# Attention steps of an audio tower: one ScalarE eviction for distances and densities, and new instruction lists

## The chip, the cores and the metric

The kernel runs on one core of one Trainium2 chip. The metric is device time in microseconds of one execution. TensorE does the matmuls into PSUM; VectorE and ScalarE take the results out and do the element work; GpSimd does the small bookkeeping of the routing and the indirect DMAs; SyncE issues the plain DMAs. Each engine works through its own list in order and meets the others at semaphores.

## The reference

64 clips of 125 x 128 features are padded, cut into 16 x 16 patches (64 tokens per clip, 4096 in all), embedded into 256 channels and normalised. Then one attention layer with 16 heads of 16 channels over the 64 tokens of a clip, with a hyperbolic distance in place of the scaled product, and a mixture of four experts with the best two per token:

```python
diff_sq = jnp.maximum(q_norm_sq + k_norm_sq - 2.0 * qk, 0.0)
denom = jnp.maximum((1.0 - q_norm_sq) * (1.0 - k_norm_sq), 1e-06)
cosh_arg = jnp.maximum(1.0 + 2.0 * diff_sq / denom, 1.0)
distance = jnp.where(cosh_arg > 1.0, jnp.arccosh(...), 0.0)
attn = jax.nn.softmax(-distance, axis=-1)
...
h = jax.nn.silu(xf @ w1[e]) * (xf @ w3[e])      # per expert, fp32
out = sum over the two chosen experts of gate * (h @ w2[e])
```

With D = diff_sq and N = denom, exp(-arccosh(1 + 2D/N)) is N / (sqrt(D) + sqrt(D + N)) squared, so an unnormalised weight needs only D, N, two square roots, a logarithm and an exponential with factor -2.

## The kernel before, in words

The program has two phases in one set of engine lists. In the first, the tokens go through in 16 pairs of tiles (`PAIRS`, 256 tokens each; u = 0 or 1 is the tile of 128 tokens). The step function of each engine, called by `walk`, is a software pipeline written out by hand: in step i it handles pair e = i + 2 (embedding), f = i + 1 (normalising, q, k, v), a = i (distances, roots) and b = i - 1 (probabilities, values, output, routing). Steps 3 to 12 are a hardware loop of two steps per turn, the others stand alone; the last step, for pair 15, is a handwritten list in which the first blocks of the expert phase are already mixed in. The order on each engine is the order of the calls in its `step`.

Per pair and tile u the part at issue is this. `turn_qk` (TensorE, L528) transposes the q and k rows with their extra rows (`aug`) into the PSUM banks D + 2u and D + 2u + 1; it waits for `aug{u}_ready`, set by `complements` on VectorE, for `data{u}_ready`, set by `copy_qk` on ScalarE, and for the banks to be read. Four factors per tile come out of these banks: `tq` twice (`q_factors`, ScalarE), and `tk` once: `k_factors(a, 0)` on ScalarE (L1346) and `k_factors(a, 1)` on VectorE (L946). `distances` (TensorE, L541) is 64 small matmuls in 32-row tiles into all four D banks, with distances D and densities N side by side in runs of 64. ScalarE's `distances` (L1307) takes out D with Relu; then VectorE's `densities` (L852) takes out N with the lower bound 1e-6. The banks are shared, so `distances(a, 1)` on TensorE waits for both evictions of u = 0. `add_density` (L864) forms D + N; `root_a` and `root_b` (ScalarE, L1316, L1320) are the two square roots; `add_roots` (L870) adds them; `logarithm` and `exponential` (ScalarE, one step later for u = 1) follow; `probabilities` (VectorE, L877) multiply by N; `values` (TensorE, L580) uses them.

ScalarE switches its table twice per step: to Sqrt (L1412) before the roots and to the logarithm's and exponential's set (L1444) before these. `keep_warm` (L639) is a matmul of the identity with constants whose result nobody reads. `router` (L623) is followed on VectorE by `logits` (L952), `routing` and, once `exponents` are there, `gates` (L1005 to L1015). `embed_stats` ends VectorE's step.

Of the kernel before, what the change touches and what calls it, by code (L numbers as in the profile page):

```python
# [181 lines left out]
def both_phases(nc, patches, w_tok, vecs, w_qkv, w_o, w_r, consts, w13, w2, out, rows, shared):  # L182
    with ExitStack() as ctx:
# [28 lines left out]
        dist = sb("dist", [128, 2, 1024])  # L212
        den = sb("den", [128, 2, 1024])
# [125 lines left out]
        def both_data(u):  # L339
# [6 lines left out]
            tk0_ready tk1_ready tq0_ready tq1_ready ty0_ready ty1_ready d_done dist_ready den_ready dsum_ready  # L346
# [138 lines left out]
        def _(pe):  # L485
# [33 lines left out]
            def project_v(p):  # L519

                wait(pe, S["hnT_ready"], p.n + 1)
                for u in range(2):
                    for c in range(KC):
                        mm = pe.matmul(PS[:, FRONT, u * DM:(u + 1) * DM], hnT[:, u, c, :], wqkv[:, c, 2 * DM:3 * DM],  # L524
                                       start=(c == 0), stop=(c == KC - 1))
                mm.then_inc(S["v_done"], 1)

            def turn_qk(p, u):  # L528
# [4 lines left out]
                wait(pe, S["den_ready"], 2 * p.n)  # L533
# [7 lines left out]
            def distances(p, u):  # L541
# [6 lines left out]
                if u == 1:  # L548
                    wait(pe, S["dist_ready"], 2 * p.n + 1)
                    wait(pe, S["den_ready"], 2 * p.n + 1)  # L550
# [90 lines left out]
            def step(i, par):  # L641
# [54 lines left out]
            def expert_hidden(b, c):  # L696
                n = FCH * b.i + c
                if b.first:
                    pe.wait_ge(S["dist_ready"], 2 * PAIRS)
                    pe.wait_ge(S["den_ready"], 2 * PAIRS)  # L700
# [94 lines left out]
        def _(dve):  # L795
# [56 lines left out]
            def densities(p, u):  # L852

                wait(dve, S["dist_ready"], 2 * p.n + u + 1)
                wait(dve, S["w_ready"], 2 * p.n - 1 + u)
                dve.tensor_scalar(den[:, u, :].rearrange("p (n q) -> p n q", n=HEADS),
                                  PS[:, D:D + 4, :].rearrange("p r (m a q) -> p (r m) a q", a=2, q=64)[:, :, 1, :],
                                  1e-6, None, ALU.max).then_inc(S["den_ready"], 1)
# [13 lines left out]
            def probabilities(p, u):  # L872
# [4 lines left out]
                dve.tensor_tensor(prob[:, u, :], dist[:, u, :], den[:, u, :], ALU.mult).then_inc(S["w_ready"], 1)  # L877
# [140 lines left out]
            def step(i, par):  # L1018
                e, f, a, b = At(i, par, 2), At(i, par, 1), At(i, par, 0), At(i, par, -1)
                if a.here:  # L1020
                    norms(a, 0)
                    k_factors(a, 1)
                    complements(a, 0)
                if b.here:
                    probabilities(b, 0)
                    probabilities(b, 1)
                if f.here:
                    scale_embed_gain(f)
                    scale_embed(f)
                if b.here:  # L1030
                    normalise(b)
                if f.here:
                    hidden_stats(f)
                if a.here:
                    densities(a, 0)
# [6 lines left out]
                if a.here:  # L1042
                    densities(a, 1)
                if b.here:
                    normalise_rows(b)
                if a.here:
                    add_density(a, 1)
# [748 lines left out]
```

## Time and profile before

| | |
|---|---|
| median of 3 runs | 1087.51 us (1086.26 to 1087.88) |
| the profiled execution | 1085.41 us, span 1083.5 us |
| ScalarE, VectorE, GpSimd busy | 698.8, 753.9, 300.1 us |
| attention phase | about the first 450 us of the span |

A timeline gives start and duration of an instruction, or of a merged run of them, the line, the operation, the tiles written and read, and in brackets how long the engine stood idle before it and who released it. Starts on one engine can come a little before the end of the instruction before, since they are pipelined.

### The profile page before, as it was taken

Reading aid. Unit: us, or ns where it says so; the run is one execution under the profiler, and the core shown is the slowest. Engines: PE = TensorE matmul, PEld = TensorE weight load, DVE = VectorE, ACT = ScalarE, POOL = GpSimd, SP = SyncE. Lnnn points to the kernel's source line nnn. Section 1 sums busy time; section 2 is a strip of 40 time slices with the busy share of each in tenths; the row PEclk is TensorE's granted clock in tenths of the full one; section 3 lists DMA queues with packets and bytes.
Section 4 is the critical chain, followed back from the end, with each engine's and each line's share of the span. In section 5 each row is a group of like instructions: output and inputs, shape, how many; then the busy total and the mean of one; then the engine's idle time right before and its main releaser. Section 6 shows DMA issues by size and latency. Waiting matters only on the chain.

```text
span 1083.5 us, 28834 instructions
## 1 busy us (share of the span) xinstructions
PE 1020.5 (94%) x9426; PEld 847.7 (78%) x9426; DVE 753.9 (70%) x1737; ACT 698.8 (64%) x1241; POOL 300.1 (28%) x503
## 2 busy tenths in 40 slices
PE   5899999999999998799999999999999999999995
PEld 3566666666666666588888888888888889999995
DVE  3578788787878888665656666556566566888882
ACT  3677777777777777754355555555555556777772
POOL 0003333323232353242322210222112222231322
PEclk8899999999999998799999999999999999999998
DMA  2001111111111124140464544555454545777741
GB/s 94 23 31 50 51 61 49 49 49 49 49 49 49 49 67 172 41 141 6 127 187 109 140 118 121 122 122 129 121 125 109 138 118 129 212 205 200 210 106 20
DMA packets 80969, 108.20 MB, mean 100 GB/s; under 512 B 8832, under 2 KB 53632, under 8 KB 80896
## 3 DMA queue, kind: packets, MB, share of 16 engines
q1 hardware_dynamic: 67744, 89.44, 27.2%
q0 software_dynamic: 13152, 17.83, 9.1%
q8 instruction: 40, 0.66, 0.3%
q14 instruction: 33, 0.27, 0.1%
HBM read 78.59 MB, written 24.45 MB: 95 GB/s over the span
## 4 chain that ended last, share of the span: by engine, by line
PE 76%; DVE 8%; ACT 7%; issue 6%; DMA 0%; POOL 0%; DVEq 0%; ACTq 0%; SPq 0%; POOLq 0%
PE PS L709 34%; PE PS L726 18%; PE PS L515 5%; PE PS L556 4%; ACT tq L1353 3%; PE PS L605 3%; PE PS L524 3%; PE PS L639 2%; DVE prob L877 2%; PE PS L692 1%; PE PS L596 1%; PE PS L623 1%; DVE dist L870 1%; PE PS L496 1%; ACT hnT L1377 1%
## 5 line engine op out<-in xcount | busy, mean ns | idle before, releaser
L709 PE MATMUL PS<-xh,wah 128*128 128x512 f32 (+1 forms) x704 | 248.4, 353 | 2.4 <-ACT wah L1452 1.4
L709 PE MATMUL PS<-xl,wah 128*128 128x512 f32 (+1 forms) x704 | 245.4, 349 | 0.0
L709 PE MATMUL PS<-xh,wal 128*128 128x512 f32 (+1 forms) x704 | 244.3, 347 | 0.0
L1102 DVE TENSOR_TENSOR hid<-PS,act 128x512 f32<-128x512 f32 (+1 forms) x176 | 102.3, 582 | 172.1 <-ACT act L1490 135.0
L1708 POOL DMA_INDIRECT result<-oy,tok x70 | 121.6, 1737 | 344.4 <-DVE oy L1094 319.9
L1452 ACT ACTIVATE wah<-wa 128x512 fp32r<-128x512 f32 x160 | 101.0, 631 | 95.8 <-PE PS L709 89.8
L726 PE MATMUL PS<-wbh,hh 128*128 128x256 f32 x560 | 159.4, 285 | 2.2 <-DVE oy L1094 2.1
L1490 ACT ACTIVATE act<-PS 128x512 f32<-128x512 f32 (+1 forms) x176 | 89.6, 509 | 110.0 <-PE PS L709 105.6
L726 PE MATMUL PS<-wbh,hl 128*128 128x256 f32 x560 | 158.6, 283 | 0.0
L726 PE MATMUL PS<-wbl,hh 128*128 128x256 f32 x560 | 158.6, 283 | 0.0
L709 PEld LDWEIGHTS PS<-xh,wah 128*128 128x128 f32 x704 | 134.3, 191 | 16.8 <-issue 1.7
L709 PEld LDWEIGHTS PS<-xh,wal 128*128 128x128 f32 x704 | 133.8, 190 | 17.2
L709 PEld LDWEIGHTS PS<-xl,wah 128*128 128x128 f32 x704 | 134.3, 191 | 12.6
L1066 DVE TENSOR_TENSOR wal<-wa,wah 128x512 fp32r<-128x512 f32 x160 | 110.5, 690 | 20.2 <-ACT wah L1452 18.9
L1452 ACT ACTIVATE hh<-hid 128x512 fp32r<-128x512 f32 (+1 forms) x176 | 95.3, 541 | 39.6 <-DVE hid L1102 33.4
L1066 DVE TENSOR_TENSOR hl<-hid,hh 128x512 fp32r<-128x512 f32 (+1 forms) x176 | 102.2, 580 | 16.7 <-ACT hh L1452 13.9
L726 PEld LDWEIGHTS PS<-wbh,hh 128*128 128x128 f32 x560 | 107.1, 191 | 7.8 <-issue 4.0
L726 PEld LDWEIGHTS PS<-wbl,hh 128*128 128x128 f32 x560 | 107.1, 191 | 3.8
L726 PEld LDWEIGHTS PS<-wbh,hl 128*128 128x128 f32 x560 | 107.1, 191 | 0.0
L639 PE MATMUL PS<-K 128*128 128x512 f32 x182 | 94.5, 644 | 0.0
L1655 POOL TENSOR_TENSOR t<-mask 128x2 f32<-128x2 f32 x16 | 3.2, 198 | 286.1 <-DVE mask L986 286.1
L556 PE MATMUL PS<-tq,tk 32*64 32x128 f32 x2048 | 45.2, 310 | 23.9 <-ACT tk L1346 21.3
(191 smaller groups left out, 1791.1 us busy)
## 6 DMA issues: line engine op xcount, KB each, us to landing
wa<-in_w SPq DMA_DIRECT2D x160, 256.0 KB, 3.4
wb<-in_w SPq DMA_DIRECT2D x160, 128.0 KB, 3.0
xg<-rows SPq DMA_DIRECT2D x13, 528.0 KB, 3.8
pt<-in_patches SPq DMA_DIRECT2D x16, 256.0 KB, 2.7
held<-h SPq DMA_DIRECT2D x16, 256.0 KB, 2.3
result<-x SPq DMA_DIRECT2D x16, 256.0 KB, 2.2
xg<-rows SPq DMA_DIRECT2D x9, 264.0 KB, 2.8
rows<-pad SPq DMA_DIRECT2D x4, 528.0 KB, 4.4
```

Source lines behind the costliest of these rows:

```text
L515: mm = pe.matmul(PS[:, TURN[u], :], hnT[:, u, c, :], wqkv[:, c, 0:2 * DM], start=(c == 0), stop=(c == KC - 1))
L524: mm = pe.matmul(PS[:, FRONT, u * DM:(u + 1) * DM], hnT[:, u, c, :], wqkv[:, c, 2 * DM:3 * DM], start=(c == 0), stop=(c == KC - 1))
L556: mm = pe.matmul(PS[64 * c:64 * c + 64, D + r, m * 128:(m + 1) * 128], tk[row, u, m, 64 * c:64 * c + 64], tq[row, u, 2 * m + c, :, :].rear ...
L605: mm = pe.matmul(PS[:, BACK, u * DM:(u + 1) * DM], at[:, g, u, :, :].rearrange("p c q -> p (c q)"), wo[:, g, :], start=(g == 0), stop=(g = ...
L639: pe.matmul(PS[:, bank, :], k("ident"), K[:, 0:512], start=True, stop=True)
L709: mm = pe.matmul(PS[:, bank + c % 2, 0:b.width], a[:, c, w, m, :], x[b.par][:, m, 0:b.width], start=(m == 0 and t == 0), stop=(m == KC - 1 ...
L726: mm = pe.matmul(PS[:, O + r // b.per, col * DM:(col + 1) * DM], a[:, c % 4, r * 128:(r + 1) * 128], w[:, c, :], start=(c == 0 and t == 0 ...
L1066: dve.tensor_tensor(dst, src, hi.bitcast(F32), ALU.subtract).then_inc(S[ready], 1)
L1102: dve.tensor_tensor(hid[:, c % 2, 0:b.width], PS[:, H3 + c % 2, 0:b.width], act1[:, c % 2, 0:b.width], ALU.mult).then_inc(S["hid_ready"], 1)
L1452: act.activation(dst, src, ACT.Copy).then_inc(S[ready], 1)
L1490: act.activation(act1[:, c % 2, 0:b.width], PS[:, H1 + c % 2, 0:b.width], ACT.Silu)\
L1708: pool.indirect_dma_start(out[:, :], bass.IndirectOffsetOnAxis(ap=tok[b.par][:, t, :], axis=0), oy[:, t, :], None, compute_op=ALU.add).the ...
```

## The change

The distance and density buffers become one tile `both`, of which `dist` and `den` are views, and ScalarE takes both halves out of PSUM in one activation with Relu. `densities` on VectorE is gone, and with it the semaphore `den_ready` and its waits on TensorE. The lower bound of 1e-6 is applied in VectorE's sum and in its product, as the first operation of a three-operand instruction. `k_factors` leaves ScalarE; VectorE does both. The lists of all three engines' steps are put in a new order.

```diff
-        dist = sb("dist", [128, 2, 1024])
-        den = sb("den", [128, 2, 1024])
+        both = sb("both", [128, 2, 2, 1024])
+        dist, den = both[:, :, 0, :], both[:, :, 1, :]
@@ VectorE
-            def densities(p, u):
...
-                wait(dve, S["den_ready"], 2 * p.n + u + 1)
-                dve.tensor_tensor(dsum[:, u, :], dist[:, u, :], den[:, u, :], ALU.add).then_inc(S["dsum_ready"], 1)
+                dve.scalar_tensor_tensor(dsum[:, u, :], den[:, u, :], 1e-6, dist[:, u, :], ALU.max, ALU.add)\
+                   .then_inc(S["dsum_ready"], 1)
...
-                dve.tensor_tensor(prob[:, u, :], dist[:, u, :], den[:, u, :], ALU.mult).then_inc(S["w_ready"], 1)
+                dve.scalar_tensor_tensor(prob[:, u, :], den[:, u, :], 1e-6, dist[:, u, :], ALU.max, ALU.mult)\
+                   .then_inc(S["w_ready"], 1)
@@ ScalarE
-                act.activation(dist[:, u, :].rearrange("p (n q) -> p n q", n=HEADS),
-                               PS[:, D:D + 4, :].rearrange("p r (m a q) -> p (r m) a q", a=2, q=64)[:, :, 0, :],
+                act.activation(both[:, u, :, :].rearrange("p a (n q) -> p n a q", n=HEADS),
+                               PS[:, D:D + 4, :].rearrange("p r (m a q) -> p (r m) a q", a=2, q=64),
                                ACT.Relu).then_inc(S["dist_ready"], 1)
@@ TensorE, step
-                    output(b)
                 if a.here:
                     distances(a, 1)
+                if b.here:
+                    output(b)
```

The steps of the other two engines, before and after, with the pair in brackets:

```
VectorE before: norms(a,0) k_factors(a,1) complements(a,0) probabilities(b,0) probabilities(b,1)
  scale_embed_gain(f) scale_embed(f) normalise(b) hidden_stats(f) densities(a,0) add_density(a,0)
  normalise_hidden(f) residual(b) residual_stats(b) densities(a,1) normalise_rows(b) add_density(a,1)
  add_roots(a,0) norms(f,1) logits(b) routing(b) complements(f,1) add_roots(a,1) gates(b) embed_stats(e)
VectorE after:  norms(a,0) complements(a,0) probabilities(b,0) probabilities(b,1) k_factors(a,0)
  k_factors(a,1) normalise(b) scale_embed_gain(f) scale_embed(f) hidden_stats(f) add_density(a,0)
  normalise_hidden(f) residual(b) residual_stats(b) add_density(a,1) normalise_rows(b) add_roots(a,0)
  norms(f,1) logits(b) routing(b) add_roots(a,1) gates(b) complements(f,1) embed_stats(e)
ScalarE before: copy_qk(a,0) squares(a,0) logarithm(b,1) exponential(b,0) tq(a,1,y) exponential(b,1)
  [Sqrt table] deviation(f) tq(a,0,q) tq(a,0,y) tq(a,1,q) k_factors(a,0) distances(a,0) copy_values(b)
  deviation(f) root_b(a,0) distances(a,1) copy_hidden(f) deviation(b) root_a(a,0) squares(f,1) copy_qk(f,1)
  copy_rows(b) copy_v(f) root_a(a,1) root_b(a,1) [Ln and Exp table] logarithm(a,0) exponents(b) copy_ranks(b)
ScalarE after:  squares(a,0) logarithm(b,1) exponential(b,0) exponential(b,1) copy_qk(a,0) tq(a,1,q)
  tq(a,0,q) tq(a,1,y) tq(a,0,y) [Sqrt table] deviation(f) distances(a,0) copy_values(b) deviation(f)
  distances(a,1) root_a(a,0) copy_hidden(f) root_b(a,0) deviation(b) copy_qk(f,1) root_b(a,1) copy_rows(b)
  squares(f,1) copy_v(f) root_a(a,1) [Ln and Exp table] exponents(b) logarithm(a,0) copy_ranks(b)
```

In the handwritten last step only `densities` is dropped and `k_factors(a, 0)` and `(a, 1)` stand behind the probabilities on VectorE; the rest of its order stays.

## Rows read from the trace of the kernel before

**Rows 1.** The page, part 1: busy time, share of the span, instructions.

```profile
PE 1020.5 (94%) x9426; PEld 847.7 (78%) x9426; DVE 753.9 (70%) x1737; ACT 698.8 (64%) x1241; POOL 300.1 (28%) x503
```

**Rows 2.** TensorE's timeline of one step: start us, us, engine, line, operation.

```profile
222.74 2.01 PE L556 MATMUL PS<-tq,tk 32*64 32x128 f32 x64 [1.24 <-ACT tk L1346]
...
231.31 1.99 PE L515 MATMUL PS<-wqkv,hnT 128*128 128x512 f32 x4 [0.15 <-ACT hnT L1377]
...
237.01 0.95 PE L623 MATMUL PS<-wr,xnT 128*128 128x4 f32 x8
...
240.86 1.07 PE L538 MATMUL PS<-K,aug 128*128 128x128 f32 x8
...
245.20 1.04 PE L538 MATMUL PS<-K,aug 128*128 128x128 f32 x8
246.19 2.15 PE L580 MATMUL PS<-v,prob 64*64 64x17 f32 x128
249.58 1.76 PE L556 MATMUL PS<-tq,tk 32*64 32x128 f32 x64 [1.23 <-ACT tk L1346]
```

**Rows 3.** TensorE's timeline, an earlier step.

```profile
169.57 1.34 PE L556 MATMUL PS<-tq,tk 32*64 32x128 f32 x64 [1.22 <-ACT tk L1346]
...
177.24 1.99 PE L515 MATMUL PS<-wqkv,hnT 128*128 128x512 f32 x4 [0.15 <-ACT hnT L1377]
...
195.52 2.01 PE L556 MATMUL PS<-tq,tk 32*64 32x128 f32 x64 [1.24 <-ACT tk L1346]
```

**Rows 4.** Windows, TensorE: stretch, length, busy (x), granted clock, DMA share, GB/s.

```profile
222.50:223.00 0.50, 0.26 (x9) 0.63 0.00 0
...
226.00:226.50 0.50, 0.50 (x2) 0.96 0.00 0
```

**Rows 5.** Groups by line and form, 50 to 400 us: busy us, mean ns.

```profile
L864 DVE TENSOR_TENSOR dsum<-dist,den 128x1024 f32<-128x1024 f32 x26 | 31.8, 1222 | 1.4
L856 DVE TENSOR_SCALAR den<-PS 128x1024 f32<-128x1024 f32 x26 | 31.7, 1220 | 16.3 <-ACT dist L1310 15.8
...
L1310 ACT ACTIVATE dist<-PS 128x1024 f32<-128x1024 f32 x26 | 26.6, 1023 | 29.6 <-PE PS L556 29.4
...
L836 DVE SCALAR_TENSOR_TENSOR h<-yg,rs,vec 128x256 f32<-128x256 f32 x26 | 11.3, 477 | 0.0
...
L946 DVE COPY tk<-PS 128x512 f32<-128x512 f32 x13 | 8.8, 680 | 0.0
...
L1346 ACT ACTIVATE tk<-PS 128x512 f32<-128x512 f32 x13 | 7.8, 602 | 0.0
```

**Rows 6.** ScalarE's timeline before the start at 222.74.

```profile
218.79 1.28 ACT L1412 ACT_TABLE_LOAD   x1
...
220.28 1.82 ACT L1353 ACTIVATE tq<-PS,K 128x512 f32<-128x512 f32 x3
221.99 0.60 ACT L1346 ACTIVATE tk<-PS 128x512 f32<-128x512 f32 x1
```

**Rows 7.** VectorE's timeline behind the router of rows 2.

```profile
238.00 0.17 DVE L952 TENSOR_TENSOR lg<-PS,rbias 128x8 f32<-128x8 f32 x1 [1.74 <-PE PS L623]
...
239.93 0.24 DVE L940 TENSOR_SCALAR aug<-aug 128x32 f32<-128x32 f32 x1
...
241.21 0.16 DVE L1005 TENSOR_TENSOR mg<-ex,mask 128x8 f32<-128x8 f32 x1
...
242.37 0.76 DVE L809 BATCH_NORM_STATS2 st<-PS 128x6 f32<-128x256 f32 x2
```

**Rows 8.** TensorE's timeline: starts of other steps, and the step of pair 14.

```profile
61.85 1.76 PE L556 MATMUL PS<-tq,tk 32*64 32x128 f32 x64 [1.44 <-ACT tk L1346]
...
411.35 1.29 PE L556 MATMUL PS<-tq,tk 32*64 32x128 f32 x64 [1.35 <-ACT tk L1346]
...
427.74 0.60 PE L632 MATMUL PS<-mask,K 128*128 128x8 f32 x2 [1.84 <-DVE mask L986]
...
428.62 1.95 PE L538 MATMUL PS<-K,aug 128*128 128x128 f32 x8
```

More of the change, by code:

```diff
@@ L521, in project_v @@
                 wait(pe, S["hnT_ready"], p.n + 1)
+                if isinstance(p.n, int) and p.n == 0:
+                    pe.wait_ge(S["const_in"], 16 * 4)
                 for u in range(2):
@@ L1026, in step @@
                     probabilities(b, 1)
+                if a.here:
+                    k_factors(a, 0)
+                    k_factors(a, 1)
+                if b.here:
+                    normalise(b)
                 if f.here:
@@ L1042, in step @@
                 if a.here:
-                    densities(a, 1)
+                    add_density(a, 1)
                 if b.here:
@@ L1050, in step @@
                     norms(f, 1)
-                if isinstance(i, int) and i == PAIRS - 3:
-                    pick_star()
                 if b.here:
+                    if isinstance(i, int) and i == PAIRS - 3:
+                        pick_star()
                     logits(b)
                     routing(b)
-                if f.here:
-                    complements(f, 1)
                 if a.here:
@@ L1061, in step @@
                     gates(b)
+                if f.here:
+                    complements(f, 1)
                 if e.here:
@@ L1210, in _ @@
             probabilities(b, 1)
+            k_factors(a, 0)
+            k_factors(a, 1)
             normalise(b)
@@ L1407, in step @@
                     exponential(b, 0)
+                    exponential(b, 1)
                 if a.here:
+                    copy_qk(a, 0)
+                    q_factors(a, 1, "row_q", 0, "tq1_ready")
+                    q_factors(a, 0, "row_q", 0, "tq0_ready")
                     q_factors(a, 1, "row_y", 1, "ty1_ready")
-                if b.here:
-                    exponential(b, 1)
+                    q_factors(a, 0, "row_y", 1, "ty0_ready")
                 act.preload_act_table(ACT.Sqrt)
@@ L1415, in step @@
                 if a.here:
-                    q_factors(a, 0, "row_q", 0, "tq0_ready")
-                    q_factors(a, 0, "row_y", 1, "ty0_ready")
-                    q_factors(a, 1, "row_q", 0, "tq1_ready")
-                    k_factors(a, 0)
                     distances(a, 0)
@@ L1425, in step @@
                 if a.here:
-                    root_b(a, 0)
                     distances(a, 1)
+                    root_a(a, 0)
                 if f.here:
                     copy_hidden(f)
+                if a.here:
+                    root_b(a, 0)
                 if b.here:
                     deviation(mv3, sd3, b, "eps_ln", "mv3_ready", "sd3_ready", "rs3_ready")
+                if f.here:
+                    copy_qk(f, 1)
                 if a.here:
-                    root_a(a, 0)
-                if f.here:
-                    squares(f, 1)
-                    copy_qk(f, 1)
+                    root_b(a, 1)
                 if b.here:
@@ L1442, in step @@
                     root_a(a, 1)
-                    root_b(a, 1)
                 act.preload_act_table_set("natural_log_exp_and_others")
+                if b.here:
+                    exponents(b)
                 if a.here:
@@ L1530, in _ @@
             q_factors(a, 1, "row_q", 0, "tq1_ready")
-            k_factors(a, 0)
             split_x(B0, 0)
```

27 lines of the change are left out of this document (2 added, 25 removed).

## The prediction

> **What bounds the kernel now.** I read the engines' shares of the page first [rows 1]: TensorE is busy in 94% of the span, so only a shorter TensorE schedule shortens the kernel. The second view was TensorE's timeline over one attention step [rows 2], because the edits lie in the steps alone; the expert stage behind them keeps its instructions. I count a step from T, the start of `distances(a, 0)`. From 222.74 to 249.58 it takes 26.84 us: T to the first `project_qk` 8.57, from there to the router 5.70, router to `turn_qk(f, 1)` 3.85, on to `turn_qk(f, 0)` 4.34, and on to the next T 4.38. Just before T, TensorE has stood idle for 1.2 us, with `tk` of ScalarE named as releaser. TensorE finishes `values` (2.15) and waits for the last factor.
>
> The third view was the same timeline of a neighbouring step [rows 3] beside the granted clock [rows 4]. In rows 2 the matmuls at T take 2.01 us instead of 1.34 and 1.21 because the granted clock falls right behind the idle stretch, from 1.00 (2.4 GHz) to 0.50 (1.2 GHz), and is back about 3.5 us later. Where it stays up, T to `project_qk` takes 7.67 (169.57 to 177.24), and the step 25.95. The low clock thus costs 0.90 us per step in which it comes. Starts of `distances(a, 0)` run from 61.85 to 411.35 over 13 steps [rows 8]: 26.88 each, so most are slow-clock steps.
>
> **The single operations.** ScalarE's eviction of 1024 elements takes 1.023 us, its copy of 512 takes 0.602 [rows 5], so 1024 more cost 0.84 on the line through both: about 1.87 us for the joint eviction. Bounds: 1.68, the slope of 0.82 ns alone over 2048 elements with no fixed cost, and 2.05, twice the present row. I take 1.87, as both rows read the same memory with the same engine. For the same 1024 elements from PSUM VectorE takes 1.220 and ScalarE 1.023 [rows 5]. The Trainium skill, "ScalarE: Activation LUTs", Rules for kernel authors, would send maximum and relu to VectorE, not ScalarE, which speaks against this edit; the trace does not bear that out for fp32 from PSUM. The same page, What ACT_TABLE_LOAD costs, gives 186 ns plus 0.833 ns per element, so 1.89 for 2048 as an estimate; by it the step would be 0.04 us longer than by the rows.
>
> VectorE loses both `densities`, 2 x 1.22 [rows 5]. It gains `k_factors(a, 0)`, 0.68, and its four add or multiply passes become three-operand ones. Such an operation takes 0.477 for 256 elements; the line through the copy of 512 (0.680) and the sum of 1024 (1.222) gives 0.41 there, so I add 0.07: 1.29 each. Bounds: 1.22, no surcharge, and 1.91, four times the row of 256 [rows 5]; of the four only `add_density(a, 0)` lies on the head's path below, where the upper bound would add 0.6 a step, 1093 in all. Sum per step on VectorE: -2.44 + 0.68 + 4 x 0.07 = -1.5 us; on ScalarE: 2 x 0.85 - 0.60 = +1.1. Neither engine is the bound by its sum. What counts is the order.
>
> **The tail of a step (`turn_qk(f, 0)` to T), shorter.** All of `probabilities` now comes earlier, as `exponential(b, 1)` no longer stands behind a factor and the copy of q and k. VectorE makes both `tk` (2 x 0.68) right behind the transposes, beside `values`. ScalarE has three `tq` left, which wait for the transposes: transposes 1.04 + hand-over 0.05 + 1.82 for three + hand-over 0.15 (the `tk` copy ends at 222.59, TensorE starts at 222.74) = 3.06 [rows 2, 6]. TensorE itself needs 0.99 to `values` and some 2.1 for it: the same. So T comes 3.06 behind `turn_qk(f, 0)`, not 4.38: -1.32. The copy of q and k now stands behind both exponentials, and `turn_qk(f, 0)` waits for it; by the order of ScalarE's list it ends some 1.5 us before it is wanted, hidden behind the `keep_warm` matmuls. If that cover was gone, each 0.1 lost there would show in full.
>
> **The head (T to `project_qk`).** The Sqrt table load, which stood before the `tq`, now stands behind them. From its start to the next operation after `deviation` takes 1.49 [rows 6], so `distances(a, 0)` on ScalarE begins at T - 0.13 + 1.49 = T + 1.36, though TensorE is ready at T + 1.2. Queued behind the load are the deviation that VectorE's `scale_embed` needs, and the eviction. Then: eviction 1.87, hand-over 0.2 (the 0.15 at 222.74 and one more semaphore, an estimate), `distances(a, 1)` 1.21 (it now stands before `output`), hand-over 0.1, second eviction to the next start 1.77, `root_a(a, 0)` 0.95 (1024 elements like the eviction, start to start), `copy_hidden` 0.60 and 0.05: T + 8.1. The parallel path, deviation - scale - statistics - `add_density` - `normalise_hidden` on VectorE, brings `hn` at T + 6.6 and TensorE's transposes and one warming matmul end at T + 8.15. I take 8.15. That is -0.42 against the slow-clock step and +0.48 against the full-clock one. I expect the clock to stay up here, because the idle stretch ahead of T is gone.
>
> **The middle (router to `turn_qk(f, 1)`), longer.** `complements(f, 1)`, which releases these transposes, moves from before `add_roots(a, 1)` to behind `gates(b)`. The logits start at 238.00, routing is over at 239.93 (1.93); complement and `add_roots` fill 1.28 up to 241.21, 1.13 without the complement; `gates` take 1.16; then the complement 0.24 and the hand-over 0.06: 4.52 [rows 7]. The logits start 0.99 behind the router, so 5.51 from router to transposes, not 3.85: +1.66. TensorE has `embed` and `ranks` to run there, some 3.9 us, then idles about 1.6 us where it idled none. Behind that wait stand the transposes, `keep_warm` and `values`: the whole rest of the step.
>
> **Sum of a step.** 8.15 + 5.70 + 5.51 + 4.34 + 3.06 = 26.76 us, against 26.88 on average: 13 x -0.12 = -1.6. The steps ahead of the first T counted here lose the gap of 1.44 [rows 8] in front of 61.85: -1.3 after 0.1 for the longer evictions. In step PAIRS - 2 there is no `embed` to cover and `turn_qk(f, 1)` waits from ranks on: TensorE idles there already for 1.84 ahead of `ranks`, which start 0.9 before the transposes at 428.62 [rows 8]; these move to 4.5 behind the logits, some 1.8 later, of which the shorter tail returns 0.9: +0.9. The handwritten tail behind it has `densities` gone from in front of the last rows and one copy less on ScalarE, against two longer evictions: -0.2. Total -2.2 us. The profiled run took 1085.41 (span 1083.5), so 1083.2 by its own time; it lay 2.1 below the median of 1087.51. On the median: 1085.3.
>
> **Rivals.** (1) The low clock goes and the head is as short as in rows 3 (7.7), because `hn` and not ScalarE sets it: 26.3 per step, 13 x -0.6 and the rest: 1079. For it: in rows 3 that length was reached. Against: two longer evictions stand in series there. (2) Slower: the low clock moves to the new idle stretch before `turn_qk(f, 1)`. There the transposes take 1.95 instead of 1.07 us when it comes [rows 8], and the `keep_warm` matmuls behind double too; with as long a low stretch as that behind 222.74, about 1.7 us are lost a time. One step with it uses up most of the forecast gain, three make it 1090, and if all had it, 1107. For it: in step PAIRS - 2 an idle stretch of 1.8 us did this. Against: there only the router lay before it, here `embed` and `keep_warm` at full width lie on both sides. (3) The eviction costs as much as two, 2.05: two in the head, +0.36 a step, 1090. (4) The clock still falls at T, since `values` and `distances` use small tiles: 8.15 + 0.9 in the head, partly absorbed, +0.5 a step: 1092. (5) The lists shift nothing because some third wait holds the period: 1087.5; against it, the gap at T stands in every step shown and its releaser is removed from its place.
>
> **How the numbers follow.** What a measurement of this kernel can tell from no change is about 0.2%, 2.2 us. The forecast (waits traded one for one) gets 0.50, and its value lies just at that border: half of it faster, half within. Rival 1: 0.15, faster. Rival 2: 0.13, of it 0.10 slower and 0.03 within. Rival 3: 0.09, slower. Rival 4: 0.10, of it 0.08 slower and 0.02 within. Rival 5: 0.03, within. Faster 0.25 + 0.15 = 0.40; within 0.25 + 0.03 + 0.02 + 0.03 = 0.33; slower 0.10 + 0.09 + 0.08 = 0.27. The range takes in rival 1 at 1079, rivals 3 and 4, the upper bound of the three-operand pass, and the first few steps of rival 2: up to 1094. The likeliest case alone spans 1082 to 1089.
>
> **What would show it.** Right: no idle stretch before `distances(a, 0)`; PEclk at 1.00 behind it; a wait of 1.5 us on `aug` in front of `turn_qk(f, 1)`, with T-to-T near 26.8; the joint eviction at 1.87; the three-operand passes at 1.29. What would make the prediction wrong: a shorter or longer chain behind the logits, since it counts in every step; PEclk of 0.5 under `keep_warm`, `tq` later than `values`, or a wait on `aug` or data before `turn_qk(f, 0)`.

## The result, and the profile after

The changed kernel takes 1090.97 us (median; 1088.64 to 1094.86), the kernel before 1087.51 beside it: a ratio of 1.0032, 95% interval 1.0021 to 1.0042, so slower by 0.3%. The forecast was 1085.3, with 0.27 for slower. The profiled execution spans 1089.4 us, 5.9 more than before.

The page, part 1, TensorE's row, and the two instruction queues of part 3 (queue: packets, MB, share of 16 engines), to which I come back:

```profile
PE 1010.9 (93%) x9426; PEld 839.2 (77%) x9426; DVE 731.2 (67%) x1721; ACT 717.7 (66%) x1225; POOL 304.2 (28%) x503
...
q8 instruction: 40, 0.66, 0.3%
q14 instruction: 33, 0.27, 0.1%
```

Against [rows 1] TensorE is busy 9.6 us less, VectorE 22.7 less, ScalarE 18.9 more, and the span is longer. TensorE's timeline of the step that answers to [rows 2]:

```profile
225.09 1.36 PE L556 MATMUL PS<-tq,tk 32*64 32x128 f32 x64
...
228.64 1.20 PE L556 MATMUL PS<-tq,tk 32*64 32x128 f32 x64 [0.64 <-ACT both L1301]
...
233.23 1.98 PE L515 MATMUL PS<-wqkv,hnT 128*128 128x512 f32 x4
...
238.94 0.95 PE L623 MATMUL PS<-wr,xnT 128*128 128x4 f32 x8
...
244.38 1.09 PE L539 MATMUL PS<-K,aug 128*128 128x128 f32 x8 [1.45 <-DVE aug L933]
...
248.74 1.04 PE L539 MATMUL PS<-K,aug 128*128 128x128 f32 x8
249.71 2.12 PE L580 MATMUL PS<-v,prob 64*64 64x17 f32 x128
251.95 1.35 PE L556 MATMUL PS<-tq,tk 32*64 32x128 f32 x64
```

The idle stretch ahead of T is gone. The new one is 1.45 us ahead of `turn_qk(f, 1)`, on `aug`. The five parts of the step are 8.14, 5.71, 5.44, 4.36 and 3.21 us, 26.86 in all; the forecast had 8.15, 5.70, 5.51, 4.34 and 3.06. The clock holds. A window of the kernel after (length, then busy us and count of TensorE's matmuls, its weight loads, VectorE, ScalarE and GpSimd; the last three figures are granted clock, DMA share, GB/s); from 150 to 200 and from 350 to 400 the granted clock is 1.00 too:

```profile
250.00:300.00 50.00, 45.44 (x670) 32.55 (x664) 38.78 (x113) 41.97 (x57) 17.18 (x37) 1.00 0.15 53
```

The groups of the eviction, the sum and the product (mean ns of one behind the busy time), 50 to 400 us:

```profile
L1301 ACT ACTIVATE both<-PS 128x2048 f32<-128x2048 f32 x26 | 48.8, 1877 | 5.3 <-PE PS L556 4.3
...
L855 DVE SCALAR_TENSOR_TENSOR dsum<-both 128x1024 f32<-128x1024 f32 x26 | 31.1, 1197 | 0.0
L869 DVE SCALAR_TENSOR_TENSOR prob<-both 128x1024 f32<-128x1024 f32 x26 | 30.6, 1220 | 0.3 <-ACT both L1346 0.3
```

So the eviction costs 1.877, and the third operand costs nothing [rows 5]. Where do the 5.9 us come from? The starts of `distances(a, 0)`, by pair, cut both spans into stretches. "Forecast" adds the terms of the prediction to the span before:

| stretch | before | forecast after | after |
|---|---|---|---|
| start to T of pair 1 | 61.85 | 60.55 | 62.27 |
| T of pair 1 to T of pair 13, 12 steps | 323.62 | 321.1 | 323.62 |
| T of pair 13 to T of pair 14 | 25.88 | 26.76 | 28.75 |
| T of pair 14 to T of pair 15 | 25.81 | 26.7 | 28.74 |
| T of pair 15 to the end | 646.3 | 646.1 | 646.0 |

Nearly all of the loss against before, 5.8 us, lies in the two steps of pairs 13 and 14. TensorE's timeline there:

```profile
410.63 1.82 PE L580 MATMUL PS<-v,prob 64*64 64x17 f32 x111
414.23 0.46 PE L580 MATMUL PS<-v,prob 64*64 64x17 f32 x17 [1.78 <-issue]
414.64 1.39 PE L556 MATMUL PS<-tq,tk 32*64 32x128 f32 x64
...
416.83 1.91 PE L639 MATMUL PS<-K 128*128 128x512 f32 x2
418.67 1.24 PE L556 MATMUL PS<-tq,tk 32*64 32x128 f32 x38
421.17 0.68 PE L556 MATMUL PS<-tq,tk 32*64 32x128 f32 x26 [1.26 <-issue]
...
425.28 1.98 PE L515 MATMUL PS<-wqkv,hnT 128*128 128x512 f32 x4 [0.21 <-ACT hnT L1361]
```

TensorE stops twice in the middle of a run of small matmuls, where nothing in the program makes it wait ("issue"). Windows of these microseconds, and SyncE's timeline just ahead of them:

```profile
413.00:415.00 2.00, 0.77 (x42) 0.74 (x50) 0.27 (x1) 1.18 (x2) 1.39 (x3) 1.00 0.96 340
415.00:417.00 2.00, 2.00 (x62) 1.80 (x46) 1.86 (x6) 0.77 (x1) 1.70 (x2) 0.76 1.01 382
417.00:419.00 2.00, 2.00 (x19) 0.50 (x25) 1.81 (x7) 1.72 (x3) 0.04 (x1) 0.50 1.06 385
```

```profile
407.28 1.93 SPq L176 DMA_DIRECT2D wa<-in_w  x4
...
410.95 2.90 SPq L176 DMA_DIRECT2D wa<-in_w  x4
414.03 4.29 SPq L179 DMA_DIRECT2D wb<-in_w  x8
```

From 407 to 421 the DMA engines are full with the expert weights (I call this the burst). The first stop ends at 414.23; behind it the clock falls from 1.00 (2.4 GHz) to 0.50 (1.2 GHz), and T to `project_qk` takes 10.64 us (425.28 - 414.64) instead of 8.14. The kernel before has the same burst at nearly the same distance from T (its `wa` loads are issued from 403.80, its T is 411.35 [rows 8]), with a DMA share near 1.0 from 404 to 418, and no such stop in it. Windows of the kernel before there:

```profile
408.00:410.00 2.00, 1.99 (x129) 1.89 (x128) 1.60 (x4) 1.99 (x4) 1.16 (x2) 1.00 1.06 375
...
416.00:418.00 2.00, 2.00 (x71) 1.50 (x70) 1.96 (x5) 1.38 (x2) 0.00 (x0) 1.00 1.03 371
```

### The profile page after: what moved, and what is told of

The parts are those of the page before. It is cut to its first block, busy times and chain, and to the rows that moved or that the text cites. A ratio compares the mean times of both kernels' runs of the same rounds, so it can differ in the third digit from the quotient of the medians.

```text
span 1089.4 us, 28700 instructions
## 1 busy us (share of the span) xinstructions
PE 1010.9 (93%) x9426; PEld 839.2 (77%) x9426; DVE 731.2 (67%) x1721; ACT 717.7 (66%) x1225; POOL 304.2 (28%) x503
## 3 DMA queue, kind: packets, MB, share of 16 engines
q1 hardware_dynamic: 67744, 89.44, 26.7%
## 4 chain that ended last, share of the span: by engine, by line
PE 80%; ACT 7%; DVE 6%; issue 6%; DMA 0%; POOL 0%; SPq 0%; DVEq 0%; ACTq 0%; POOLq 0%
PE PS L709 34%; PE PS L726 18%; PE PS L515 6%; PE PS L639 5%; PE PS L556 4%; ACT both L1301 3%; PE PS L539 3%; PE PS L580 3%; PE PS L526 3%; PE PS L693 1%; PE PS L623 1%; ACT both L1307 1%; ACT hnT L1361 1%; PE PS L614 1%; PE PS L496 1%
## 5 line engine op out<-in xcount | busy, mean ns | idle before, releaser
L639 PE MATMUL PS<-K 128*128 128x512 f32 x182 | 88.4, 608 | 0.0
L1638 POOL TENSOR_TENSOR t<-mask 128x2 f32<-128x2 f32 x16 | 6.3, 396 | 284.3 <-DVE mask L979 284.3
L1301 ACT ACTIVATE both<-PS 128x2048 f32<-128x2048 f32 x32 | 60.0, 1877 | 13.3 <-PE PS L556 12.4
```

What stands on the lines that cost most here:

```text
L639: pe.matmul(PS[:, bank, :], k("ident"), K[:, 0:512], start=True, stop=True)
L1301: act.activation(both[:, u, :, :].rearrange("p a (n q) -> p n a q", n=HEADS), PS[:, D:D + 4, :].rearrange("p r (m a q) -> p (r m) a q", a= ...
```

## The experiments

Theory A: TensorE's own instructions are fetched by DMA too and come late in the burst; a run of small matmuls uses them up faster than they come. The rest of the loss or gain is the trade of the prediction. The rivals stand with each run. "Step" is the mean from T of pair 5 to T of pair 13 in the profiled execution: 26.99 before, 26.81 after. The runs were timed in three rounds, each beside the kernel before, whose median was 1088.29 beside e1 to e4, 1088.04 beside e5 to e8 and 1087.50 beside e9 to e12; so the ratios compare better than the medians.

| run | edit | median us | ratio to before (95%) | step us |
|---|---|---|---|---|
| e1 | after, weights loaded early | 1086.49 | 0.9988 (0.9977 to 0.9998) | 26.80 |
| e2 | before, weights loaded early | 1086.41 | 0.9985 (0.9970 to 1.0000) | 26.97 |
| e3 | after, complement back | 1071.71 | 0.9844 (0.9816 to 0.9873) | 25.36 |
| e4 | before, operations alone | 1104.04 | 1.0151 (1.0131 to 1.0172) | 28.07 |
| e5 | after, weights loaded late | 1087.38 | 0.9996 (0.9981 to 1.0011) | 26.80 |
| e6 | e3 and e5 together | 1068.81 | 0.9836 (0.9818 to 0.9854) | 25.36 |
| e7 | before, complement moved | 1086.29 | 0.9989 (0.9976 to 1.0002) | 26.69 |
| e8 | after, output first | 1133.93 | 1.0439 (1.0399 to 1.0478) | 30.19 |
| e9 | after, 20 matmul calls added at the start | 1089.11 | 1.0011 (0.9993 to 1.0029) | 26.78 |
| e10 | before, 55 matmul calls added at the start | 1092.63 | 1.0047 (1.0029 to 1.0065) | 26.77 |
| e11 | after, k factor back on ScalarE | 1097.39 | 1.0091 (1.0059 to 1.0123) | 27.22 |
| e12 | after, lists alone | 1147.68 | 1.0558 (1.0527 to 1.0590) | 30.88 |

### The burst taken out of the way: e1, e2, e5

In e1 and e2 the sixteen weight loads stand in an early step of SyncE, for expert 0 whatever the router chose, and tiny loads at the old place keep the semaphores. In e5 they keep the right expert and wait:

```diff
@@ e1, e2, SyncE, step -1
+                        sp.dma_start(shared.wa[:, c, :, :, :].rearrange("p b c d -> p (b c d)"), w13[0, c]).then_inc(S["early"], 16)
+                        sp.dma_start(shared.wb[:, c, :], w2[0, c]).then_inc(S["early"], 16)
@@ e5, SyncE, ahead of the weight loads
             e = shared.expert(sp, Part(0))
+            sp.wait_ge(S["d_done"], 2 * PAIRS - 2)
             for c in range(FCH):
                 shared.load_wa(sp, w13, e, c)
```

> The changed kernel, but the 16 weight loads of the first expert blocks are issued during step -1 (always expert 0, under a semaphore of their own), and at their old place only 16 tiny loads stand; the blocks of the chosen expert so use the weights of expert 0, which leaves the choice out of the computation. Theory A (TensorE's own instruction supply is slowed by the weight burst once its idle stretch before the distances is gone): the idle stretches named issue of 1.78 us in the values of pair 12 and 1.26 us in the second distances of pair 14's step shrink below 0.3 each, the low clock behind the first goes, and the steps from 385.89 to 443.38 (28.7 and 28.7) take 26.8 each: about 4 us less in all. Theory B (the last two steps are long because of the new order itself, the wait for the complement and the clock): these steps stay at 28.7, time unchanged within 1 us.

> The kernel before with the same early loads of weights (again always expert 0 in the first blocks), as a control. Theory A: no stall named issue stood there in the kernel before at that place, as the idle 1.3 us ahead of the distances covered it, so the steps from 385.47 to 437.16 stay at 25.9 and 25.8 and the time changes by less than 1 us. Theory B: the same. If it gets faster by as much as the changed kernel does in its counterpart, the burst costs both kernels alike and explains no difference.

> The changed kernel with one edit: SyncE waits for distances(14, 1) on TensorE before it issues the 16 weight loads of the first expert blocks, so the burst of transfers lies beside projections and transposes with wide tiles, and not beside the small matmuls of values and distances. Theory A (TensorE's own instructions come late when the transfers fill the DMA engines, and only runs of small matmuls with no idle stretch ahead of them notice): the stalls of 1.78 and 1.26 us and the low clock behind them go, the two steps fall from 28.7 to about 26.9, 1087 us in all, as with the loads taken out of this stretch altogether. Rival B (the burst costs the same wherever it lies, by contention in the memory): the steps stay near 28.7 and the time near 1091. Rival C (the later weights are late for the first expert block): a new wait behind 450 us, 1090 or more.

e1 is 4.5 us faster than the changed kernel (1086.49 against 1090.97), e5 3.6 (1087.38); the intervals of their ratios, 0.9977 to 0.9998 and 0.9981 to 1.0011, lie below that of the changed kernel, 1.0021 to 1.0042. The two steps of pairs 13 and 14 take 27.05 and 26.94 in e1, 27.08 and 26.96 in e5, instead of 28.75 and 28.74. TensorE's timeline of e1, then of e5:

```profile
409.70 2.06 PE L584 MATMUL PS<-v,prob 64*64 64x17 f32 x128
411.86 1.37 PE L560 MATMUL PS<-tq,tk 32*64 32x128 f32 x64
```

```profile
409.37 2.06 PE L581 MATMUL PS<-v,prob 64*64 64x17 f32 x128
411.53 1.35 PE L557 MATMUL PS<-tq,tk 32*64 32x128 f32 x64
...
440.27 1.50 PE L557 MATMUL PS<-tq,tk 32*64 32x128 f32 x39 [1.10 <-issue]
```

`values` runs through in one piece. So theory B of e1 falls, and rival B of e5: the same burst beside projections with wide tiles costs nothing that the two steps show. In the kernel before, the early loads leave the two steps as they were (25.89 and 25.78 against 25.88 and 25.81). The median of e2 is 1.9 us below the kernel before beside it, more than the 1 us expected, but the interval of its ratio reaches 1.0000; if that difference is real, as much of e1's is not owed to the two steps. With the burst away from both kernels, e1 and e2 take the same time, 1086.49 and 1086.41: what is left of the change gains nothing that the medians show.

A stop is not tied to that burst alone, though. Behind T of pair 15 e1 stops for 0.99 us (at 440.46) and e5 for 1.10, at the place where the changed kernel stops for 0.18; the stretch from there to the end is 0.6 and 1.3 us longer than after. And e2 has a stop just ahead of T of pair 2, with the DMA engines idle (the second line is a window of TensorE alone):

```profile
88.14 0.41 PE L584 MATMUL PS<-v,prob 64*64 64x17 f32 x12 [1.25 <-issue]
...
87.00:88.00 1.00, 0.00 (x0) 1.00 0.00 0
```

### Where the stops fall: e9, e10

The stops do not fall just anywhere. I counted the trace's matmul records from one stop to the next (after, e3 and e11 stop at the same places): from 17 before the end of `values(13)` to 38 into `distances(14, 1)` are 17 + 64 + 4 + 2 + 38 = 125; from the first place to 25 into `distances(15, 0)` are 374, which is 3 x 124.7. That suggests that the instruction stream comes in blocks, with a border every 125 records, so I shifted the stream:

```diff
@@ TensorE, step, behind turn_qk(f, 0)
+                if isinstance(i, int) and i == -2:
+                    for _ in range(20):
+                        pe.matmul(PS[0:64, D, 0:17], K[0:64, 0:64], K[0:64, 0:17], start=True, stop=True)
```

> The changed kernel with 20 small matmuls (64 x 17, result read by nobody) added on TensorE in its idle stretch between embedding and the first turn_hidden. The stalls named issue fall at fixed places of TensorE's list: counted in matmuls they lie 125 apart or a multiple of it (17 before the end of values(13), then 125 later, 38 into distances(14, 1), then 3 x 125 later, 25 into distances(15, 0)). Theory A (the instruction stream comes in blocks of about 125 matmuls, and with the DMA engines full a block takes about 7 us): 20 more matmuls ahead move every such place 20 matmuls forward: none at x17 of values(13), since the block that was late there is now asked for before the burst; the one in distances(14, 1) at x46 left instead of x26 and about 2.6 us long instead of 1.3. Time near 1091. Rival D (the stall hangs on the state of the matmul pipe or of a wait, and not on the place in the stream): x17 and x26 again, 1.8 and 1.3 us.

> The kernel before with 55 such small matmuls added at the same place. By the count, a block of TensorE's stream now begins 51 into values(13) and the next one 48 into distances(14, 0), so that 1.2 us of matmuls, the idle stretch ahead of distances(14, 0) of 1.35 and 0.9 more lie between them, 3.5 us in all, under the burst of weight loads. Theory A with a block at 7 us: the idle stretch covers only a part, and a stall of 3 us or so with x16 left of distances(14, 0), in a kernel that showed none: 1090. Then it was the place of the block borders, and not the idle stretch alone, that kept the kernel before free of it. Rival E (the idle stretch ahead of distances covers it, as the theory of the first runs had it): no stall over 1 us, 1088.

I had miscounted: one such call leaves two records, so the shifts are 40 and 110 records, not 20 and 55. By the same rule, e9 then has its borders at 71 of `values(13)` and, 125 later, 2 records ahead of `distances(14, 1)`, in the `keep_warm` there. In the kernel before, e7 below shows a border 43 records into `distances(4, 0)`, by a stop of 0.15 us. Carried on over two steps of 344 records in the code (steps 3 to 12 are a loop of two), 43 + 128 - 688 + 5 x 124.7, that gives 106 of `values(13)`; less 110 and plus 125, a border at 121 of `values(13)`, 7 before its end. Measured, e9 and then e10:

```profile
413.52 0.59 PE L639 MATMUL PS<-K 128*128 128x512 f32 x1
416.67 1.22 PE L639 MATMUL PS<-K 128*128 128x512 f32 x1 [2.56 <-issue]
```

```profile
416.36 0.41 PE L580 MATMUL PS<-v,prob 64*64 64x17 f32 x7 [3.52 <-issue]
```

Both places are met, e9's to within one record and e10's (7 of 128 left) exactly, though by a count that was put right only when the result was known; e10's own small stop of 0.28 us, 61 records into `distances(4, 0)`, lies 3 records off that count. The stop inside `values(13)` is gone in e9, as expected. The one left is 2.56 us long, and that this meets the 2.6 of the expectation is luck, since that was worked out for another place. (The two steps take 58.9 us together, no less than the 57.5 after, since the clock falls behind this stop too; the profile of e9 is ahead by 1.7 us already at T of pair 5, see the end.) e9 has a further stop, of 0.74 us, 37 records into `distances(13, 0)`, 2 x 125 ahead of its 71 of `values(13)` and outside the burst. e8 below is a check that needs no added matmuls: it has the 8 records of `output` between the same two stops, and the second falls 30 records into `distances(14, 1)` instead of 38. Rival D falls. e10 shows a stop of 3.52 us in the kernel before, which had none, and behind it the clock at 0.50: its steps of pairs 13 and 14 take 55.41 us together instead of 51.69. So the idle stretch ahead of T does not by itself protect that kernel: move the borders, and it stops. Rival E was meant for a stop behind that stretch, though, and this one lies ahead of it; that case did not arise. (The median of e10 also holds a later first step, 40.34 instead of 36.48, since the added matmuls themselves took 9.4 us at the start; the two steps are the measure here.)

How long it takes in the burst from one block to the next is read from two stops in a row: 414.23 to 421.17 after, 6.9 us; 395.15 to 401.72 in e3, 6.6; 419.53 to 426.02 in e11, 6.5. TensorE's own work between two such borders takes some 5.7 us in the kernel after (6.94 less the stop of 1.26). In the kernel before the borders at 106 of `values(13)` and 26 of `distances(14, 1)` lie 7.3 us apart (409.6 to 416.9 by the timeline), since it idles 1.35 and 0.43 us between them: just enough.

The traces hold the blocks themselves, as packets of the queue q8, 16384 bytes each (their times are in the trace's DMA records; the page gives only their number). After, such packets run from 411.86 to 412.97, 418.74 to 419.68 and 422.72 to 423.80. The two stops end 1.26 and 1.49 us behind the ends of the first two. It is so in every run: the attention matmuls of all 14 traces have 31 stops named issue of 0.23 us or more, and each ends 1.2 to 1.6 us behind the end of a packet of q8. So it was this packet that TensorE waited for. The packet does not take longer in the burst (0.9 to 1.1 us); it starts later. With the burst there (after) the one that ends the first stop starts 6.56 us behind `turn_qk(f, 1)`, without it 4.18 (e1) and 4.20 (e5); the next one starts 4.5 us behind the border after, and about 1.4 in e1. In the kernel before the packet starts 3.25 us behind `turn_qk(f, 1)` at 405.87, and 3.41 in e2 without the burst: it is not held up. By the count, TensorE entered the block ahead of it at 403.4, just before the burst, and in the changed kernel at 407.1, as the burst began. That this small difference decides is argued from these times; no run varied it alone. Between 163.1 and 385.8 q8 moves nothing after, while the hardware loop repeats two steps already fetched (pairs 5 to 12), and no run of small matmuls stops there.

The Trainium skill, "Runtime: NRT & Kernel Launch", Instruction fetch mechanics, says that an engine's instructions come in blocks of 16 KiB, 256 instructions, over a DMA queue of its own while the block before is executed, and that the cost is mostly hidden. The size agrees: q8 above moved 0.66 MB in 40 packets (41 packets in e9 and e10, the kernels with matmuls added), and 125 records with their 125 weight loads are 250 of 256 instructions. That the cost is hidden holds here beside wide matmuls and in the loop; in runs of small matmuls there were stops of up to 1.25 us with the DMA engines idle (e2), and of up to 3.52 in the burst (e10).

### The parts of the change: e3, e7, e4, e12, e8, e11

e3 takes the one moved line back, e7 makes that move alone in the kernel before:

```diff
@@ e3, VectorE, step (e7: the reverse, in the kernel before)
+                if f.here:
+                    complements(f, 1)
                 if a.here:
                     add_roots(a, 1)
                 if b.here:
                     gates(b)
-                if f.here:
-                    complements(f, 1)
```

> The changed kernel with complements(f, 1) put back in front of add_roots(a, 1) and gates(b) on VectorE. By the prediction's middle part: the idle 1.3 to 1.5 us on aug in front of turn_qk(f, 1) goes, the period falls from 26.8 to about 25.4 and 14 steps give 20 us: 1071 us. Rival (something else is right behind: the copy of q and k for the tile 0 is late, or TensorE's instruction supply in values and distances): less than half of it, 1080 or more, with a new idle stretch before turn_qk(f, 0) or named issue inside the small matmuls.

> The kernel before with one edit: complements(f, 1) behind gates(b) on VectorE, as in the changed kernel. By the step of the prediction on the middle, turn_qk(f, 1) starts 5.5 us behind the router instead of 3.85, and all behind it moves along, since nothing in this kernel's tail is shorter: 28.4 us a step, 14 steps with 1.5 us each, about 1108. Rival: the idle stretch of 1.2 us ahead of distances(a, 0) takes it up, because the last factor hangs on another chain of ScalarE: 27.3 a step, 1092.

e3 is 1.6% faster than before (1071.71 against the 1088.29 beside it): the step falls to 25.36, with no wait on `aug`. TensorE's timeline:

```profile
258.88 1.07 PE L539 MATMUL PS<-K,aug 128*128 128x128 f32 x8
```

So the one line costs the changed kernel 1.45 us a step (26.81 against 25.36). In the kernel before the same line costs nothing, against my expectation of 1108. TensorE's timeline of e7:

```profile
268.93 1.09 PE L538 MATMUL PS<-K,aug 128*128 128x128 f32 x8 [1.36 <-DVE aug L940]
...
276.92 1.20 PE L556 MATMUL PS<-tq,tk 32*64 32x128 f32 x64 [0.57 <-ACT tk L1346]
...
284.45 1.98 PE L515 MATMUL PS<-wqkv,hnT 128*128 128x512 f32 x4 [0.16 <-ACT hnT L1377]
```

The new wait of 1.36 is there, and the one ahead of T shrinks from 1.23 [rows 2] to 0.57. ScalarE's timeline of the last three `tq`, before and then in e7:

```profile
247.12 1.82 ACT L1353 ACTIVATE tq<-PS,K 128x512 f32<-128x512 f32 x3
```

```profile
274.45 1.84 ACT L1353 ACTIVATE tq<-PS,K 128x512 f32<-128x512 f32 x3 [0.25 <-PE PS L538]
```

Before, ScalarE starts them without a wait, 0.9 us after the transposes end (245.20 + 1.04 [rows 2]); in e7 it has come so far that it waits 0.25 us for the transposes. So part of the wait at T hung on ScalarE's list (exponentials and table load ahead of the factors), not on the transposes. And with 0.57 the clock stays at 1.00: T to `project_qk` takes 7.53 here instead of 8.57, and the mean step comes to 26.69 in place of 26.99. The expectation missed the first of these; its rival (27.3 a step) had it, but priced the clock at nothing.

e4 has the operations of the change in the old lists, e12 the new lists with the old operations. Both change the same lines in opposite directions:

```diff
@@ e4 (e12: the reverse, in the changed kernel)
-                    densities(a, 0)
...
-                               PS[:, D:D + 4, :].rearrange("p r (m a q) -> p (r m) a q", a=2, q=64)[:, :, 0, :],
+                               PS[:, D:D + 4, :].rearrange("p r (m a q) -> p (r m) a q", a=2, q=64),
```

> The kernel before with only the joint eviction and the lower bound inside sum and product; lists, k factors and TensorE's order as before. The eviction of 1.88 replaces 1.02 + 1.22 before add_density, so dsum comes 0.4 earlier per tile and VectorE loses 2.4 us; nothing of it stands before T, where ScalarE's factors set the wait. Theory: the step's length hardly moves (26.9, low clock behind the idle stretch stays), 1087 within 3 us, so that the loss of the change sits in the lists. Rival: the eviction itself costs, as root_b and copy_hidden stand behind it on ScalarE: +0.4 a step, 1093.

> The changed kernel with the joint eviction undone: ScalarE takes out the distances alone, VectorE the densities ahead of each add_density with the lower bound, sum and product have two operands again; lists and k factors as changed. By the prediction's way of counting: distances(a, 1) starts 0.3 us later, at T + 3.75, and densities(a, 0) lies on VectorE's path to hn, 1.2 us more: the head grows from 8.4 to about 9.5, 14 steps, 1106. Then the eviction pays 1.1 us a step within the new lists, though it cost 1.2 within the old ones. Rival: the joint eviction pays nothing here either, 1091.

Both are far slower than expected. In e4 the long eviction stands ahead of `copy_values` and `copy_hidden`. TensorE, then ScalarE:

```profile
237.15 1.99 PE L603 MATMUL PS<-wo,at 128*128 128x256 f32 x8 [1.01 <-ACT at L1351]
...
242.73 1.98 PE L515 MATMUL PS<-wqkv,hnT 128*128 128x512 f32 x4 [1.01 <-ACT hnT L1360]
```

```profile
234.73 1.88 ACT L1293 ACTIVATE both<-PS 128x2048 f32<-128x2048 f32 x1 [1.52 <-PE PS L554]
236.50 0.59 ACT L1351 ACTIVATE at<-PS 128x512 f32<-128x512 f32 x1
```

Two waits of 1.01 a step. In e12 TensorE waits for the density eviction, which VectorE reaches only behind `scale_embed` and `hidden_stats`. TensorE, then VectorE:

```profile
255.95 1.95 PE L558 MATMUL PS<-tq,tk 32*64 32x128 f32 x64 [2.87 <-DVE den L859]
```

```profile
254.62 1.23 DVE L859 TENSOR_SCALAR den<-PS 128x1024 f32<-128x1024 f32 x1
```

I had priced the eviction's duration (0.3 us on TensorE's path) and not its place in VectorE's list; the wait is 2.87, and the clock falls behind it (1.95 for these matmuls instead of 1.20). Operations and lists pay only together: 28.07 and 30.88 a step apart, 26.81 together, 26.99 before.

e8 undoes the order on TensorE alone, e11 the move of one k factor:

```diff
@@ e8, TensorE, step
-                if a.here:
-                    distances(a, 1)
                 if b.here:
                     output(b)
+                if a.here:
+                    distances(a, 1)
@@ e11, ScalarE, step
                     q_factors(a, 0, "row_y", 1, "ty0_ready")
+                    k_factors(a, 0)
@@ e11, VectorE, step
-                    k_factors(a, 0)
                     k_factors(a, 1)
```

> The changed kernel with one edit: output(b) stands before distances(a, 1) on TensorE again. Theory: output waits for copy_values, which stands behind the long eviction of u = 0, so TensorE idles about 1 us there, and distances(a, 1), the second eviction and copy_hidden all come later: the head grows from 8.4 to about 9.4, 14 steps, 1105 in all. Rival: the new list of ScalarE alone gives back what the longer eviction costs, and the order on TensorE does not matter: 1091.

> The changed kernel with k_factors(a, 0) back on ScalarE, behind the four q factors and ahead of the Sqrt table load (VectorE keeps k_factors(a, 1); the last handwritten step stays as changed). By the prediction's tail, ScalarE has 0.60 more between the transposes and T: distances(a, 0) starts 0.6 later behind turn_qk(f, 0), with an idle stretch of 0.6 ahead of it, 14 steps, 1099. Rival: the q factors are ready well ahead and the copy is hidden behind values, 1091.

e8, TensorE:

```profile
248.37 1.99 PE L605 MATMUL PS<-wo,at 128*128 128x256 f32 x8 [1.03 <-ACT at L1352]
...
254.90 3.52 PE L515 MATMUL PS<-wqkv,hnT 128*128 128x512 f32 x4 [1.95 <-ACT hnT L1361]
```

The expected idle microsecond ahead of `output` is there; a second wait of 1.95 and the clock at half behind it (3.52 for four matmuls instead of 1.98) were not expected, so the step is 30.19 and not 27.8. e11 behaves as expected, a little cheaper: an idle stretch of 0.55 instead of 0.6 ahead of T, and 0.41 a step:

```profile
255.43 1.34 PE L556 MATMUL PS<-tq,tk 32*64 32x128 f32 x64 [0.55 <-ACT tk L1336]
```

### The two findings together: e6

> The changed kernel with complements(f, 1) back in front of add_roots(a, 1), as in the kernel before, and with the weight loads held back until distances(14, 1). With the complement back alone it was 1071.7 with two steps of 27.5 where the others take 25.4, and stalls of 2.07 and 1.02 us in them. Theory A: both go, 2 x 2.0 us less, 1067.5. Rival: the stalls stay, or move to the last step, 1071.7.

e6 has the line of e3 and the wait of e5. It computes all that the reference does, takes 1068.81 us, and beats both kernels, by 1.6% against before (0.9836, 0.9818 to 0.9854). Its steps of pairs 13 and 14 take 26.46 and 26.42 instead of 27.52 and 27.55 in e3. The second stop is gone. A shorter first one is left at the same border, against the expectation that both go, although the weight loads are issued only from 399.55 here (the second line is a window of TensorE alone):

```profile
393.63 0.46 PE L581 MATMUL PS<-v,prob 64*64 64x17 f32 x17 [0.92 <-issue]
...
392.00:393.00 1.00, 0.71 (x50) 1.00 0.00 0
```

Its packet of q8 runs from 391.35 to 392.28, right behind another load (`xg`, issued at 387.70; DMA share 0.76 from 389 to 391). Behind the stop the clock falls. Holding the weights back thus takes away the longer part of the loss and not all of it.

The ratios of e3 and e6 overlap, so that the late loads help here rests on the two profiles.

## Why the prediction was wrong, point by point

- **The change part by part, head, tail and middle**: the sum of 26.76 a step met 26.81 from pair 5 to pair 13. The complement behind `gates(b)` cost what was said, 5.44 against 5.51 from router to `turn_qk(f, 1)`; the tail was 3.21 against 3.06.
- **Eviction and third operand**: 1.877 for the forecast 1.87. The formula of the Trainium skill, "ScalarE: Activation LUTs", What ACT_TABLE_LOAD costs, gives an estimate of 1.89, and the trace agrees. The surcharge of 0.07 for three operands was wrong: 1.197 and 1.220 against 1.222 [rows 5]. It had been drawn from a line through operations of other sizes.
- **The step that failed** is "Sum of a step", where the idle stretch at T went in as pure gain, step 13 as an ordinary one and step 14 with 0.9 for another wait. Nothing in the sum was set aside for TensorE's instruction supply. By the table above the two steps cost 2.0 us more each than forecast, 4.0 of the total miss of 8.1; e1 and e5 give 3.5 of them back in the profile. The rest of these steps, 27.0 against 26.7, is small. What TensorE waited for were the packets of its instructions, held up by the burst of weight loads.
- **The 12 steps before** cost 2.5 more than forecast, with the same term left out. Two of them, those of pairs 3 and 4, take 27.76 and 27.64 and hold stops named issue of 0.55 and 0.62; together they are 1.9 of the 2.5. e9, with the borders shifted, has no such stop there and takes 26.76 and 26.84, but has one of 0.77 in the step of pair 1, which takes 27.68 instead of 26.81: the loss moved, and little of it went.
- **Ahead of T of pair 1**: forecast -1.3, measured +0.4. The gap of 1.44 was closed, but in the step of pair 0 T to `project_qk` takes 9.10 instead of 8.37. `distances(0, 1)` is even earlier there, 3.42 behind T against 3.77; then TensorE waits 1.05 us for `hn` of VectorE, and in this step there is no `output` to fill the time:

```profile
44.13 1.12 PE L504 MATMUL PS<-K,hn 128*128 128x128 f32 x4 [1.05 <-DVE hn L849]
```

Another 1.2 lie ahead of T of pair 0 and cannot be laid to the change: that T is at 37.64 after and at 35.41 in e5, which has the same lists up to there (T of pair 1 at 62.27 and 61.36).
- **The rivals**: (1) fell, the head was 8.14 and not 7.7. (2) was right that the low clock would come back elsewhere and wrong on the place: behind 1.45 us of idling ahead of `turn_qk(f, 1)` it stayed at 1.00 in every step up to that of pair 13. It fell behind the 1.78 us inside `values`, and ahead of `turn_qk(f, 1)` only in the step of pair 14, where it had been low before as well [rows 8]. (3) and (4) fell: the eviction took 1.877, and the clock stayed up at T. (5) fell too, since the waits did trade places.
- **What the trace of before could have shown**: the burst under the small matmuls, and how fast these pass: 128 records of `values` in 2.1 us, 8 of `keep_warm` in 3.6. With the burst in that place and no idle stretch left, a stop of one or two microseconds was a rival to price. The view of TensorE's waits named issue only once in the steps, for 0.2 us, so the price could not be read from it.

The deeper error is one of reading the change as a trade. The wait on `tk` was seen as hanging on the transposes alone, so the moved complement had to be paid in full in either kernel. e7 shows that in the kernel before it is free, and e3 that it alone keeps the new lists from a gain of 1.6%.

## What to carry to other kernels

Where an edit removes the idle stretch around a long run of small matmuls, look for what fills the DMA engines at that time: the engine's instructions use them too, and a burst can be moved under wide matmuls with one wait. A stop named issue inside a run of equal matmuls is the sign of it. When a change to hand-ordered lists comes out even, undo its moves one at a time before it is dropped, since one line may cost all that the others gain. And price an operation by its place in its engine's list and by what queues behind it, not by its duration: the two halves of this change alone were 1.5% and 5.6% slower.

## What the runs showed of the hardware

- TensorE's stops inside runs of small matmuls fall at multiples of about 125 matmul records (250 instructions) of its list, and 40 or 110 more records at the start of the kernel moved them by that, to within 3 records.
- Each of the 31 stops of 0.23 us or more (30 in such runs, one in `keep_warm`) ended 1.2 to 1.6 us behind the end of a 16384-byte packet of the queue q8. In the burst this packet took no longer, but started 2.4 to 3.1 us later (after against e1).
- With the DMA share near 1.0, it was 6.5 to 6.9 us from one such stop to the next; the longest stop was 3.52 us. With the DMA engines idle there were stops of 1.25 (e2) and 0.92 us (e6).
- In the kernel before, most idle stretches of 1.2 us ahead of `distances(a, 0)` were followed by a granted clock of 0.50; those of 1.22, 1.33 and 1.35 us at 169.57, 385.47 and 411.35 were not. Nor were 0.57 (e7) and 0.55 us (e11) there, or 1.45 us ahead of `turn_qk(f, 1)` with `keep_warm` behind it (after). Stops inside `values` of 0.92 (e6) and 1.78 us (after) were.
- A three-operand instruction with two fp32 tensors of 1024 elements takes VectorE as long as the two-operand one, 1.20 to 1.22 us.
